# Mixture of 64 experts packed into 48 tiles of 128 inner units, and a shorter three-way split in the attention projections

## What was changed

Every fourth expert is cut into three pieces of 32 inner units, and each piece is laid beside one of the three experts before it, so that four experts fill three tiles of 128 units: 48 tiles in place of 64 experts. The host lays the weights out so. The down product of a fourth expert is summed from three matmuls of 32 rows per token tile. The loop is written out for all 48 tiles, and the first six weight tiles are loaded during the routing stage. GpSimd adds the one inside the sigmoid, and VectorE multiplies gate by up. The output evictions are released by quarters, and the rounding of the sum, which was a stage of its own, is done at the end of the same stage by ScalarE and VectorE per token tile. In the projections, the third piece is written as bf16 by the subtraction itself, and where there is a rotation ScalarE makes the first piece and VectorE rotates unit u before it splits unit u - 1. The diff, cut; renamed indices and removed lines that are printed above are left out:

```diff
-MOE_E, MOE_K, MOE_F, MOE_UNROLL, MOE_RING = 64, 8, 96, 32, 6
+MOE_E, MOE_F, MOE_N, MOE_RING = 64, 96, 48, 6
...
+        wf = wst.sbuf("wf", [P, MOE_RING, KT, 2, P])
+        df = wst.sbuf("df", [P, MOE_RING, D])
+        loads = [nc.alloc_semaphore(f"moe_loaded{r}", num=SEM_MOE + r) for r in range(MOE_RING)]
         normalize(nc, g)
...
+                        sp.dma_start(wf[:, i, :, :, :], I["moe_up"][i]).then_inc(loads[i], 16)
+                        sp.dma_start(df[:, i, :], I["moe_down"][i]).then_inc(loads[i], 16)
...
-        with nc.Fori(0, MOE_E // MOE_UNROLL) as turn, Stage(nc, "moee") as st:
-            R, U = MOE_RING, MOE_UNROLL
-            LAG = 3
+        with Stage(nc, "moee") as st:
+            R, H, U, LAG = MOE_RING, 9, MOE_N, 3
+            LAST = MOE_E - 1
+            def before(i):
+                return 4 * (i // 3) + i % 3
+            def experts(i):
+                return range(before(i), before(i + 1))
+            def pieces(e):
+                n, r = 3 * (e // 4), e % 4
+                return [(n + r, slice(0, MOE_F))] if r < 3 else [(n + i, slice(MOE_F, P)) for i in range(3)]
...
+            def wait_evicted(engine, e, q):
+                if q < by_act(e):
+                    engine.wait_ge(o_act, act_until(e) + q + 1)
+                else:
+                    engine.wait_ge(o_dve, dve_until(e) + q - by_act(e) + 1)
...
+            db = st.sbuf("db", [P, H, D], BF16)
...
+            hb = st.sbuf("hb", [P, H, TOK], BF16)
...
+            accb = st.sbuf("accb", [P, NT, D], BF16)
...
+                    for i in range(R, U):
+                        sp.wait_ge(cast, i - R + 1)
+                        sp.dma_start(wf[:, i % R, :, :, :], I["moe_up"][i]).then_inc(loads[i % R], 16)
+                        sp.dma_start(df[:, i % R, :], I["moe_down"][i]).then_inc(loads[i % R], 16)
...
+                    def cast_weights(i):
+                        pool.wait_ge(loads[i % R], 32 * (i // R + 1))
+                        if i >= R:
+                            pool.wait_ge(u_done, i - R + 1)
+                        if i >= H:
+                            pool.wait_ge(o_done, 4 * before(3 * ((i - H) // 3 + 1)))
+                        nc.gpsimd.tensor_copy(wb[:, i % R, :, :, :], wf[:, i % R, :, :, :])
+                        nc.gpsimd.tensor_copy(db[:, i % H, :], df[:, i % R, :]).then_inc(cast, 1)
+                    AHEAD = 2
+                    for i in range(AHEAD):
+                        cast_weights(i)
+                    for i in range(U):
+                        pool.wait_ge(exp_done, i + 1)
+                        nc.gpsimd.tensor_scalar(ex[:, i % 4, :], ex[:, i % 4, :], 1.0, MOE_BIG, ALU.add,
+                                                ALU.min).then_inc(one_plus, 1)
+                        if i + AHEAD < U:
+                            cast_weights(i + AHEAD)
...
-                        if e >= LAG:
-                            i = e - LAG
-                            pe.wait_ge(h_done, i + 1)
...
+                        if i >= LAG:
+                            pe.wait_ge(h_done, i - LAG + 1)
+                            for e in experts(i - LAG):
+                                for q in range(4):
+                                    if e >= 1:
+                                        wait_evicted(pe, e - 1, q)
+                                    for t in range(2 * q, 2 * q + 2):
+                                        parts = pieces(e)
+                                        for n, (j, rows) in enumerate(parts):
+                                            last = nc.tensor.matmul(
+                                                po[:, t, :], hb[rows, j % H, t * P:(t + 1) * P], db[rows, j % H, :],
+                                                start=(n == 0), stop=(n == len(parts) - 1))
+                                    last.then_inc(o_done, 1)
...
+                        if i >= LAG:
+                            for e in experts(i - LAG):
+                                if e >= 2:
+                                    act.wait_ge(used, e - 1)
+                                for q in range(by_act(e)):
+                                    act.wait_ge(o_done, 4 * e + q + 1)
+                                    nc.scalar.copy(eo[:, e % 2, 2 * q:2 * q + 2, :],
+                                                   po[:, 2 * q:2 * q + 2, :]).then_inc(o_act, 1)
...
+                    for t in range(NT):
+                        act.wait_ge(summed, t + 1)
+                        nc.scalar.copy(accb[:, t, :], acc[:, t, :]).then_inc(rounded, 1)
...
-                            nc.vector.tensor_scalar(ex[:, e % 4, :], ex[:, e % 4, :], 1.0, MOE_BIG, ALU.add,
-                                                    ALU.min).then_inc(one_plus, 1)
-                        if e >= LAG:
-                            i = e - LAG
...
+                        if i >= LAG:
+                            for e in experts(i - LAG):
+                                for q in range(by_act(e), 4):
+                                    dve.wait_ge(o_done, 4 * e + q + 1)
+                                    if e >= 2:
...
+                                for t in range(NT):
+                                    wait_evicted(dve, e, t // 2)
+                                    last = nc.vector.scalar_tensor_tensor(
+                                        out=acc[:, t, :], in0=eo[:, e % 2, t, :], scalar=wsel[:, t, e:e + 1],
+                                        in1=acc[:, t, :], op0=ALU.mult, op1=ALU.add)
+                                    if e == LAST:
+                                        last.then_inc(summed, 1)
+                                if e < LAST:
+                                    last.then_inc(used, 1)
+                        if 1 <= i <= U:
+                            j = i - 1
+                            dve.wait_ge(inv_done, j + 1)
+                            nc.vector.tensor_tensor(gb[:, j % 4, :], gb[:, j % 4, :], ex[:, j % 4, :],
                                                     ALU.mult).then_inc(gated, 1)
...
-        with Stage(nc, "moef") as st:
...
+                            dve.wait_ge(gated, j + 1)
+                            dve.wait_ge(u_read, j + 1)
+                            if j >= H:
+                                dve.wait_ge(o_done, 4 * before(3 * ((j - H) // 3 + 1)))
+                            nc.vector.tensor_tensor(hb[:, j % H, :], gb[:, j % 4, :], ub[:, j % 4, :],
+                                                    ALU.mult).then_inc(h_done, 1)
+                    for t in range(NT):
+                        dve.wait_ge(rounded, t + 1)
+                        nc.vector.tensor_tensor(res[:, t, :], res[:, t, :], accb[:, t, :], ALU.add)
...
                 slots = [(stack, n) for n in range(stacks[0].shape[1]) for stack in stacks]
                 for u in steps:
+                    if u < len(units):
+                        (w, ws, bias, tables, src, out), half = units[u]
+                        width = w.shape[2]
+                        if rotary:
+                            act.wait_ge(rotated, u + 1)
+                            if u >= 2:
+                                act.wait_ge(sent[u % 2], 32 * (u // 2))
+                            nc.scalar.copy(parts[0:width, u % 2, 0, :], qf[0:width, u % 2, :]).then_inc(first_done, 1)
+                        else:
+                            act.wait_ge(proj, u + 1)
+                            if u >= 2:
+                                act.wait_ge(split_done, u - 1)
+                            nc.scalar.activation(qf[0:width, u % 2, :], pm[0:width, u % 2, :], ACT.Identity,
+                                                 bias=0.0 if bias is None else bias).then_inc(taken, 1)
+                    if u < NT and vb is None:
+                        act.wait_ge(v_proj, u + 1)
...
+                        nc.scalar.copy(vaug[:, u, :, 0:hd], pv[:, u % 2, 0:heads * hd].rearrange(
+                            "p (h d) -> p h d", d=hd)).then_inc(v_done, 1)
                     if u < len(slots):
                         stack, n = slots[u]
                         flat = stack[:, n, :, :].rearrange("p h t -> p (h t)").bitcast(F32)
                         nc.scalar.activation(flat, g["ones"][:, 0:1].broadcast_to([P, flat.shape[1]]), ACT.Copy,
...
+                    (w, ws, bias, tables, src, out), half = units[u]
                     width = w.shape[2]
                     now = qf[0:width, u % 2, :]
+                    dve.wait_ge(proj, u + 1)
+                    if u >= 1:
+                        dve.wait_ge(rotated, u)
+                    link(nc.vector.tensor_tensor(by_s(t1[0:width, :]), by_s(pm[0:width, u % 2, :]),
+                                                 table(tables[0], width, half), ALU.mult))
+                    nc.vector.tensor_tensor(by_s(now), by_s(pw[0:width, u % 2, :]),
```

(167 more changed lines are left out.)

63 lines of the change are left out of this document (8 added, 55 removed).

## The computation

```python
B, S, H, E, I = (4, 256, 256, 64, 96)
layer_w0 = jax.lax.ragged_dot(sorted_inputs, gate_k, group_sizes, preferred_element_type=jnp.bfloat16)
layer_w1 = jax.lax.ragged_dot(sorted_inputs, up_k, group_sizes, preferred_element_type=jnp.bfloat16)
intermediate = jax.nn.silu(layer_w0) * layer_w1
expert_out = jax.lax.ragged_dot(intermediate, down_k, group_sizes, preferred_element_type=jnp.bfloat16)
...
out = jnp.einsum('tke,tk->te', unsorted, routing_weights.astype(jnp.float32))
return out.reshape(B, S, H).astype(jnp.bfloat16)
```

## The kernel as it stood

| what | us |
|---|---|
| median of three runs (2651.52 to 2652.37) | 2651.7 |
| the profiled execution's own time | 2660.67 |
| its span | 2658.6 |
| TensorE matmul busy | 2099.5 (79%) |
| VectorE busy | 1832.5 (69%) |
| ScalarE busy | 1346.9 (51%) |
| GpSimd busy | 583.0 (22%) |

### Profiler output for the unedited kernel

One profiled execution on the slowest core, in us unless ns is written; L12 is line 12 of the kernel. 1 busy time (PEld: TensorE's weight loads), 2 busy tenths in 40 slices (PEclk: granted clock), 3 DMA queues, 4 the chain that ended last, 5 costly groups with the idle time before them and its releaser, 6 DMA issues. The chain is left out here.

```text
span 2658.6 us, 35498 instructions
## 1 busy us (share of the span) xinstructions
PE 2099.5 (79%) x11529; PEld 1344.7 (51%) x11529; DVE 1832.5 (69%) x3840; ACT 1346.9 (51%) x2550; POOL 583.0 (22%) x689
## 2 busy tenths in 40 slices
PE   5999999975675566487586689567999999966978
PEld 3676676753332233255365335345667676742545
DVE  5877788765999899874588686548334353558835
ACT  4666666545887788534433336532434333341651
POOL 2332233312554454210253100111101010101000
PEclk8999999987666766578678779768999999985989
DMA  5000000001110210040320210023000000014000
GB/s 194 1 3 3 2 3 1 1 11 58 42 42 3 76 40 27 25 140 5 70 59 7 69 46 3 17 75 154 2 2 0 1 0 2 1 60 98 27 34 16
DMA packets 62766, 94.49 MB, mean 36 GB/s; under 512 B 9787, under 2 KB 56459, under 8 KB 60023
## 3 DMA queue, kind: packets, MB, share of 16 engines
q1 hardware_dynamic: 59340, 87.81, 10.6%
q0 software_dynamic: 1728, 4.22, 0.7%
q10 hardware_dynamic: 1536, 0.49, 0.1%
HBM read 80.53 MB, written 10.49 MB: 34 GB/s over the span
## 5 line engine op out<-in xcount | busy, mean ns | idle before, releaser
L1250 DVE SCALAR_TENSOR_TENSOR moe_acc<-moee_eo,moee_wt,moe_acc 128x256 f32<-128x256 bf16 x512 | 229.6, 514 | 0.3
L761 DVE SCALAR_TENSOR_TENSOR l_acc<-l_px,l0w_chan,l_acc 128x253 f32<-128x253 f32 (+2 forms) x288 | 137.5, 477 | 100.0 <-POOL l_acc L729 99.4
L1163 POOL TENSOR_TENSOR moee_hb<-moee_gb,moee_ub 96x1024 bf16<-96x1024 bf16 x64 | 146.9, 2296 | 228.3 <-DVE moee_gb L1257 228.3
L1176 PE MATMUL moee_pu<-moe_xb,moee_wb 128*96 128x512 bf16 x256 | 101.1, 537 | 100.6 <-DVE moee_ub L1232 100.6
L1212 ACT CAST moee_eo<-moee_po 128x512 bf16<-128x512 f32 x224 | 115.3, 594 | 80.6 <-PE moee_po L1187 80.6
L1187 PE MATMUL moee_po<-moee_db,moee_hb 96*128 96x256 bf16 x512 | 110.5, 389 | 45.0 <-DVE moee_eo L1241 27.5
L1176 PE MATMUL moee_pg<-moe_xb,moee_wb 128*96 128x512 bf16 x256 | 100.7, 536 | 34.0 <-POOL moee_db L1148 24.0
L3012 DVE SCALAR_TENSOR_TENSOR l3b_sz<-l3b_sig,l3b_pz 128x256 f32<-128x256 f32 x48 | 20.2, 421 | 142.3 <-ACT l3b_sig L2990 142.3
L350 PE MATMUL ln_pt<-ident,xn 128*128 128x128 f32 x176 | 40.6, 424 | 98.3 <-DVE xn L281 98.3
L1176 PEld LDWEIGHTS moee_pu<-moe_xb,moee_wb 128*96 128x96 bf16 x256 | 35.1, 161 | 163.9 <-DVE moee_ub L1232 141.6
L1662 ACT ACTIVATE l3xa_ex<-l3xa_pS 128x512 f32<-128x512 f32 x128 | 74.1, 605 | 85.9 <-PE l3xa_pS L1575 81.5
(11 more groups left out here) (623 smaller groups left out, 5894.8 us busy)
## 6 DMA issues: line engine op xcount, KB each, us to landing
moee_wf<-in_moe_up SPq DMA_DIRECT2D x64, 192.0 KB, 2.4
l3w_w_in<-in_l_w_in SPq DMA_DIRECT2D x1, 8224.0 KB, 26.0
m1b_bc<-bc_rows SPq DMA_DIRECT2D x16, 512.0 KB, 6.2
l0w_w_in<-in_l_w_in SPq DMA_DIRECT2D x1, 6448.0 KB
moee_df<-in_moe_down SPq DMA_DIRECT2D x64, 96.0 KB, 2.1
l_qs<-parts_q SPq DMA_DIRECT2D x36, 128.0 KB
l0w_w_out<-in_l_w_out SPq DMA_DIRECT2D x1, 3072.0 KB
parts_q<-l_pieces SPq DMA_DIRECT2D x16, 192.0 KB, 2.5
```

The costliest lines, as they stand in the source:

```text
L761: nc.vector.scalar_tensor_tensor(out=a, in0=px[:, 0:S - (L0_CONV - 1 - c)], scalar=w, in1=a, op0=ALU.mult, op1=ALU.add).then_inc(tap_done, 1)
L1163: nc.gpsimd.tensor_tensor(hb[:, e % 3, :], gb[:, e % 4, :], ub[:, e % 4, :], ALU.mult).then_inc(h_done, 1)
L1176: last = nc.tensor.matmul(ps[0:MOE_F, half, :], wb[:, e % R, k, n * MOE_F:(n + 1) * MOE_F], xb[:, k, half * 512:(half + 1) * 512], start=( ...
L1250: last = nc.vector.scalar_tensor_tensor(out=acc[:, t, :], in0=eo[:, i % 2, t, :], scalar=wt[:, i, t:t + 1], in1=acc[:, t, :], op0=ALU.mult ...
```

## Expected

VectorE was taken to bound the expert stage, at about 400 us, 68 less. 2651.7 - 68 - 4 (rounding) - 12 (attention projections) = 2568 us, with 2540 to 2606 eight times in ten.

## Timing with the edit

Faster: a run takes 3.0% less time than it did.

The kernel takes 2571.91 us, the median of four runs (2567.04 to 2576.17); the kernel before took 2651.61 in four. The ratio is 0.9701, with an interval of 0.9682 to 0.972: faster, by 80 us. The profiled execution took 2567.04 us, with a span of 2565.0.

The account below looks back on a forecast made before the run.

Parts of the forecast that it names:

- VectorE sets the pace of the expert stage: Expert stage before the change: VectorE is busy 446.28 of 468.00 us, more than TensorE, ScalarE or GpSimd.
- VectorE's list: Expert stage: VectorE's work after the add-one leaves, 48 tiles replace 64 and the final product arrives, 375 us.
- the product that VectorE took over: Expert stage: gate times up moves from GpSimd to VectorE, priced like the gate product, 48 x 677 ns, 32.5 us.
- the 13 kept for fill and drain: Expert stage: of 22 idle us, 13 stay because the written-out loop fills and drains once and weights arrive during routing.
- the 12 allowed for waits on the order of steps with two experts: Expert stage: 12 us more idle time allowed for waits on the ordering of double-expert steps.
- The 96.7 us of the add-one: Expert stage: moving the sigmoid's add-one to GpSimd takes 96.7 us off VectorE's work.
- The single fill: Expert stage: the written-out loop fills and drains once instead of twice, part of keeping 13 of 22 idle us.
- The weights' arrival during routing: Before the expert stage: weights arrive during routing, part of keeping 13 of 22 idle us.
- the 4 us forecast: After the expert stage: dropping the separate rounding stage saves 4 us more.
- The attention projections: Rotary split: VectorE loses two 426 ns casts per unit, 12 us; the plain one loses 3.4; 12 us in all.
- an allowance of 3 for the other engines' order: Attention projections: TensorE's and ScalarE's order may eat part of the saving, leaving 12 us in all.
- The way to slower: Expert stage: short matmuls and GpSimd's round trip stall queues; tile 10.5 us, not 8; kernel about 2672; slower 0.04.

## Looking back

### Why the prediction was right

The forecast was 2568 us, and 2571.9 were measured. The main cause is VectorE's shorter list of work in the expert stage, and the largest part of it is the packing: with 64 tiles of one expert each in place of 48 and all else as changed, the kernel took 2618.5 us, 46.6 more, and VectorE's five groups summed to 451.1 us against 396.8. That the forecast came within 4 us is in part luck: two errors of 22 us in the expert stage cancelled.

- That VectorE sets the pace of the expert stage held. It was idle for 22 of 474 us before and for 14 of 400 after. Stage and rounding together were forecast to lose 72 us; from the first weight cast to the next layer norm they went from 474.0 to 400.1, 73.9 less.
- VectorE's list was forecast at 375 us (its terms add to 374) and came to 396.8. The accumulations were held at 229.6 and took 238.8; the product that VectorE took over was priced like the gate product, 32.5 us, and took 45.1. For both the forecast put the collision with GpSimd's add at nothing: 29 accumulations and 15 products that began just after the start of an add took 0.7 to 0.8 us longer than the others. With the add back on VectorE and GpSimd only casting weights, the same two groups took 225.7 and 33.3 us.
- The forecast added 25 us of idle time to the list, and the stage came out 3.3 us longer than the list. VectorE was idle for 14 us: the 13 kept for fill and drain were right, and the 12 allowed for waits on the order of steps with two experts did not come. The forecast also took no account of the overlap of the records: where one group's last instruction ends after the next group's first begins, the sum counts the time twice, 14 us in the kernel after and 21 in the kernel before. This error of some 22 us cancelled the one of the point above.
- The 96.7 us of the add-one were read as VectorE's work that goes away. They were mostly a collision with GpSimd's product. With the add-one put back on VectorE, and the product left there too, it took 20.2 us, and the kernel 2564.6, no slower than with the add on GpSimd. The exchange of the two operations alone, in the kernel before, gained 6 us (2647.8).
- The single fill was right in kind: with the same list of 451 us on VectorE, the stage with the written-out loop was 16.8 us shorter than the one with the loop of two turns, which was idle for 14.8 us at the start of its second turn. The weights' arrival during routing took 3 us off ahead of the first cast. The rounding gave less than the 4 us forecast: from the end of the last accumulation to the next layer norm there were 5.7 us and are 3.9.
- The attention projections were given 12 us, after an allowance of 3 for the other engines' order, and their own stretches show 5: 1.8 less in the first and 4.4 less in the third, 1.3 more in the second, where the traces differ by 2. The step that failed is that a shorter VectorE list shortens each projection: in the second, ScalarE's cast waits 3.44 us for a store, and ScalarE's clearings end last. Timed alone, the new projections took 6 to 14 us off; for the part beyond 5 the traces show no cause.
- The way to slower did not come about. TensorE's down products, with 24 short matmuls for every fourth expert, stood idle for only 14.0 us in all, ScalarE waited for GpSimd's add for 1.2 us in all, and a tile took 8.3 us (400 / 48), not 10.5.

By ratios to the kernel before, the exchange gives 6 us (0.9979), and from the run without packing to the changed kernel the packing gives 46 (0.9876 to 0.9701). What lies between, 27 us (0.9979 to 0.9876), is the written-out loop, the early loads, the release by quarters and the rounding with the attention projections; it is a difference of two runs, and only the projections of it were timed alone.

### What to carry to other kernels

Price a change by the list of the engine that sets the pace, and set the sum of its groups beside its busy time first: where the records of the groups overlap, the sum is longer than the work. Packing pays where that engine's cost does not depend on how many partitions are filled: here the eviction of an up product took 1210 ns with 96 and 1215 with 128, and three full tiles for four partly filled ones took a quarter off that step. And before an operation is moved to GpSimd because it looks slow on VectorE, see what GpSimd does while it runs: here the operation to move was the one on GpSimd, and the other could have stayed.

### What the runs showed of the hardware

VectorE's instructions slow down beside GpSimd's, by kind and by when they begin. The add-one on bf16 in SBUF took 412 to 414 ns while GpSimd was idle, and 1186 to 1625 beside GpSimd's products. The accumulations, which read two tensors from SBUF, took 0.47 us alone and up to 1.29 when they began within 0.5 us of the start of GpSimd's add; those that began more than 1 us after it took 0.47 again while the add still ran. Beside GpSimd's casts of weights they took 0.61 to 0.72 us in the kernel before. So the time that GpSimd is at work does not set the loss: the 512 accumulations took 229.6 us beside 221 us of GpSimd's work in the kernel before, where the add-one met its products, and 238.8 beside 240 in the kernel after. Their sum goes with the number of them that took over 1 us: 4 in the former, 29 in the latter, 49 with the exchange alone (254.5 us), 59 without packing (254.8), and none with GpSimd casting only (225.7). The eviction of the up product, which reads PSUM, took 1210 to 1218 ns on average in all six kernels.

The Trainium skill, in GPSIMD Engine Reference, section 8 (Key points), says that GpSimd shares its SBUF interfaces with VectorE and contends with VectorE instructions in a 2-port perf mode or with two SBUF inputs. The traces agree for the accumulations and the up evictions, by the numbers just given; they do not show in which mode the add-one ran. They agree only in part for the gate product, which also has two SBUF inputs: 33 of 48 ran almost wholly beside one of GpSimd's adds in the kernel after and took 674 to 692 ns, no longer than alone; with the exchange alone some took longer, and the mean was 753 ns.

GpSimd's add and minimum on 128 x 1024 bf16 values took 3.64 us even in the first step of the stage, while VectorE was still nearly idle, and 3812 ns on average on 96 x 1024; its product of two tensors of 96 x 1024 took 2296 ns on average in the kernel before, although the add reads only one.
